# Key statistics of a cross attention: the mean of a head's projection as a column of turned weights

### What does this kernel compute?

```python
H, D = 8, 128
f_k = layer_norm(ctx, ln_g, ln_b) @ w_in.T          # per head: 128 elements
kn = jnp.linalg.norm(f_k, axis=-1)
cosine_sim = dots / (qn[..., :, None] * kn[..., None, :])
k_var = jnp.var(f_k, axis=-1, ddof=1)
k_ratio = 2.0 * jnp.minimum(k_var, 1.0) / (k_var + 1.0)
```

### Which lines change?

The 128 columns of each head's weights are turned by an orthogonal matrix: column 0 of the head becomes the sum of its columns divided by the root of 128, and every other column is shifted by one and the same vector, `wshift`. The sum of squares of a head's projection stays what it was, and the square of its column 0 is the mean's share of it. ScalarE writes that square to `msq` (8 elements per tile, four in each of two PSUM banks, 128 columns apart). The products with `wbar_parts`, the reduction to `msum` and two of GpSimd's operations go away, and bank 0 is used by the turned rows alone. The turned weights are made once, in the memory of Y, and are split into `w_hi` and `w_lo` from there. The order of the rest of the work is kept. The diff, without the lists of signals at its head:

```diff
@@ -227,12 +227,10 @@
         XT_lo = kp_f[:, 2 * NQ * P:4 * NQ * P].rearrange("p (a n) -> p a n", a=2)
         w_hi = kp_f[:, 4 * NQ * P:4 * NQ * P + H * D]
         w_lo = kp_f[:, 4 * NQ * P + H * D:4 * NQ * P + 2 * H * D]
-        wbar_hi = kp_f[:, 4 * NQ * P + 2 * H * D:4 * NQ * P + 2 * H * D + H]
-        wbar_lo = kp_f[:, 4 * NQ * P + 2 * H * D + H:4 * NQ * P + 2 * H * D + 2 * H]
-        wbar_parts = kp_f[:, 4 * NQ * P + 2 * H * D:4 * NQ * P + 2 * H * D + 2 * H]
         maskT_f = maskT[:, :, :].rearrange("p a n -> p (a n)").bitcast(F32)
         sq = maskT_f[:, 0:2 * H * D].rearrange("p (a n) -> p a n", a=2)
         Y = view([NQ, H * D])
+        w_turned = Y[:, 0, :]
         T0 = 640
         tri = view([T0 + P])
         t4 = view([B, P])
@@ -242,7 +240,8 @@
         krstd = sb("krstd", [P, NQ])
         ss = sb("ss", [P, 2, NQ, H])
         kw = sb("kw", [P, 2, NQ, H])
-        msum = sb("msum", [P, 2, NQ, H])
+        msq = sb("msq", [P, 2, NQ, H])
+        wshift = sb("wshift", [P, H])
         kt1 = sb("kt1", [P, NQ, H])
         kt2 = sb("kt2", [P, NQ, H])
         kr = sb("kr", [P, 2, NQ, 32])
@@ -690,24 +689,18 @@
 
                 G = b * QUADS + c
                 c2 = c % 2
-                pool.wait_ge(*at("msum", G + 1))
+                pool.wait_ge(*at("ssum", (G + 1) * NQ))
                 if G > 0:
                     pool.wait_ge(*at("kr", G))
-                pool.tensor_tensor(kt1[:, :, :], msum[:, c2, :, :], msum[:, c2, :, :], ALU.mult) \
+                pool.tensor_tensor(kt2[:, :, :], ss[:, c2, :, :], msq[:, c2, :, :], ALU.subtract) \
                     .then_inc(mark("k_ratio"), 1)
-                pool.wait_ge(*at("k_ratio", G * 4 + 1))
-                pool.tensor_scalar(kt1[:, :, :], kt1[:, :, :], -1.0 / D, None, ALU.mult).then_inc(mark("k_mean2"), 1)
-                pool.wait_ge(*at("k_mean2", G + 1))
-                pool.wait_ge(*at("ssum", (G + 1) * NQ))
-                pool.tensor_tensor(kt2[:, :, :], kt1[:, :, :], ss[:, c2, :, :], ALU.add) \
-                    .then_inc(mark("k_ratio"), 1)
-                pool.wait_ge(*at("k_ratio", G * 4 + 2))
+                pool.wait_ge(*at("k_ratio", G * 3 + 1))
                 pool.tensor_scalar(kt1[:, :, :], kt2[:, :, :], 1.0 / (D - 1), 1.0, ALU.mult, ALU.add) \
                     .then_inc(mark("k_ratio"), 1)
-                pool.wait_ge(*at("k_ratio", G * 4 + 3))
+                pool.wait_ge(*at("k_ratio", G * 3 + 2))
                 pool.tensor_scalar(kt2[:, :, :], kt2[:, :, :], D - 1.0, 2.0 / (D - 1), ALU.min, ALU.mult) \
                     .then_inc(mark("k_ratio"), 1)
-                pool.wait_ge(*at("k_ratio", G * 4 + 4))
+                pool.wait_ge(*at("k_ratio", G * 3 + 3))
                 pool.wait_ge(*at("k_inv", G + 1))
                 if not (static(b) and G == 0):
                     pool.wait_ge(*at("a_ps", (G - 1) * NQ))
@@ -842,13 +835,14 @@
                 if not (isinstance(b, int) and t < 2):
                     act.wait_ge(*at("ssum", b * KT + (t - 1)))
                 if j == 0 and not (static(b) and b * QUADS + c < 2):
-                    act.wait_ge(*at("k_ratio", (b * QUADS + c - 2) * 4 + 2))
+                    act.wait_ge(*at("k_ratio", (b * QUADS + c - 2) * 3 + 1))
                     act.wait_ge(*at("k_norm", b * QUADS + c - 1))
                 for h in range(H):
-                    ins = act.activation(sq[:, j % 2, h * D:(h + 1) * D],
-                                         PS[:, 1 + 2 * (j % 2) + h // 4, h % 4 * D:(h % 4 + 1) * D], ACT.Square,
-                                         accum_out=ss[:, c % 2, j, h:h + 1])
-                ins.then_inc(mark("ssum"), 1)
+                    act.activation(sq[:, j % 2, h * D:(h + 1) * D],
+                                   PS[:, 1 + 2 * (j % 2) + h // 4, h % 4 * D:(h % 4 + 1) * D], ACT.Square,
+                                   accum_out=ss[:, c % 2, j, h:h + 1])
+                act.activation(msq[:, c % 2, j, :].rearrange("p (a h) -> p a h", a=2),
+                               PS[:, 1 + 2 * (j % 2):3 + 2 * (j % 2), 0:512:D], ACT.Square).then_inc(mark("ssum"), 1)
 
             def step(b, c, prev, cur, nxt):
                 G0 = b * QUADS + c
@@ -873,9 +867,8 @@
                     act.activation(tri[:, 0:T0 - T_COL], PS[:, 5, 0:T0 - T_COL], ACT.Copy)
                     act.activation(tri[:, T0 - T_COL:T0 + P], PS[:, 6, 0:T_COL + P], ACT.Copy).then_inc(mark("a_ev"), 1)
 
-            act.wait_ge(*at("wT", 2))
-            act.activation(w_hi, wT[:, W_IN:W_IN + H, :].rearrange("p h d -> p (h d)"), ACT.Copy) \
-                .then_inc(mark("w_hi"), 1)
+            act.wait_ge(*at("w_turned"))
+            act.activation(w_hi, w_turned, ACT.Copy).then_inc(mark("w_hi"), 1)
             xt(0, 0)
             phase_a(act, step)
 
@@ -1142,13 +1135,6 @@
             def step(b, c, prev, cur, nxt):
 
                 G0 = b * QUADS + c
-                if cur:
-                    dve.wait_ge(*at("mean_ps", G0 + 1))
-                    if not (static(b) and G0 < 2):
-                        dve.wait_ge(*at("k_ratio", (G0 - 2) * 4 + 1))
-                    dve.tensor_reduce(out=msum[:, c % 2, :, :],
-                                      in_=PS[:, 0, 0:2 * NQ * H].rearrange("p (n a h) -> p n h a", n=NQ, a=2),
-                                      axis=AX.X, op=ALU.add).then_inc(mark("msum"), 1)
                 if prev:
                     dve.wait_ge(*at("k_norm", G0))
                     ch(dve.reciprocal(kw[:, (c - 1) % 2, :, :], kw[:, (c - 1) % 2, :, :]))
@@ -1158,7 +1144,7 @@
                 if nxt:
                     norm_rows(b, c + 1)
                 if prev:
-                    dve.wait_ge(*at("k_ratio", (G0 - 1) * 4 + 3))
+                    dve.wait_ge(*at("k_ratio", (G0 - 1) * 3 + 2))
                     dve.reciprocal(kt1[:, :, :], kt1[:, :, :]).then_inc(mark("k_inv"), 1)
                     scaled(b, c - 1, 2)
                     scaled(b, c - 1, 3)
@@ -1178,11 +1164,15 @@
             dve.tensor_reduce(out=wbar[:, :], in_=wT[:, W_IN:W_IN + H, :], axis=AX.X, op=ALU.add) \
                 .then_inc(mark("wbar"), 1)
             dve.wait_ge(*at("wbar"))
-            ch(dve.tensor_copy(wbar_hi, wbar[:, :]))
-            dve.tensor_tensor(wbar_lo, wbar[:, :], wbar_hi.bitcast(F32), ALU.subtract)
+            root = float(D) ** 0.5
+            ch(dve.scalar_tensor_tensor(wshift[:, :], wbar[:, :], -1.0 / root, wT[:, W_IN:W_IN + H, 0],
+                                        ALU.mult, ALU.add))
+            ch(dve.tensor_scalar(wshift[:, :], wshift[:, :], 1.0 / (root - 1.0), None, ALU.mult))
+            turned = w_turned.rearrange("p (h d) -> p h d", h=H)
+            ch(dve.tensor_tensor(turned, wT[:, W_IN:W_IN + H, :], bc(wshift[:, :].unsqueeze(2), [P, H, D]), ALU.add))
+            dve.tensor_scalar(turned[:, :, 0], wbar[:, :], 1.0 / root, None, ALU.mult).then_inc(mark("w_turned"), 1)
             dve.wait_ge(*at("w_hi"))
-            dve.tensor_tensor(w_lo, wT[:, W_IN:W_IN + H, :].rearrange("p h d -> p (h d)"), w_hi.bitcast(F32),
-                              ALU.subtract).then_inc(mark("wbar_lo"), 1)
+            dve.tensor_tensor(w_lo, w_turned, w_hi.bitcast(F32), ALU.subtract).then_inc(mark("w_lo"), 1)
             ch(dve.memset(kr[:, :, :, :], 0.0))
             dve.memset(kr[:, :, :, H:H + 1], 1.0).then_inc(mark("kr_set"), 1)
             norm_stats(0, 1)
@@ -1627,8 +1617,6 @@
             def turn_x(G1, c1):
 
                 pe.wait_ge(*at("k_x", G1 + 1))
-                if not isinstance(G1, int) or G1 > 0:
-                    pe.wait_ge(*at("msum", G1))
                 for j in range(NQ):
                     ins = turn(PS[:, 0, j * P:(j + 1) * P], X[:, c1 % QUADS * NQ + j, :])
                 ins.then_inc(mark("xt_ps"), 1)
@@ -1674,11 +1662,6 @@
                 if cur:
 
                     pe.wait_ge(*at("xt_lo", G0 + 1))
-                    for n in range(NQ):
-                        hi, lo = (a[:, c % 2, n * P:(n + 1) * P] for a in (XT_hi, XT_lo))
-                        mm(PS[:, 0, 2 * n * H:2 * (n + 1) * H], hi, wbar_parts, True, False)
-                        ins = mm(PS[:, 0, 2 * n * H:(2 * n + 1) * H], lo, wbar_hi, False, True)
-                    ins.then_inc(mark("mean_ps"), 1)
                     project(b, c, 0)
                     project(b, c, 1)
                 if prev:
@@ -1695,7 +1678,7 @@
                     sums(b, c - 1, 3)
 
             turn_x(0, 0)
-            pe.wait_ge(*at("wbar_lo"))
+            pe.wait_ge(*at("w_lo"))
             phase_a(pe, step)
```

More of the change, by code:

```diff
@@ L32 @@
     "dve": [
-        "wbar", "wbar_lo", "ln0_var", "ln0", "ln0b_var", "xq", "q_mean", "small_cp", "q_ss", "qratio",
+        "wbar", "w_turned", "w_lo", "ln0_var", "ln0", "ln0b_var", "xq", "q_mean", "small_cp", "q_ss", "qratio",
         "covsum", "meanx", "cov_ss", "feats", "wp_var", "h1", "h1T", "wp_logit", "coef8", "coef",
@@ L51 @@
```

(2 more changed lines are left out.)

### What does the profiler show before the change?

The page is one execution under the profiler, slowest core; times in us unless marked ns, Lnnn a source line. Parts: engine busy times, 40 slices in busy tenths (PEclk is TensorE's granted clock), DMA queues, the critical chain, the costliest instruction groups (busy, mean ns, idle before and its releaser), DMA issues.

```text
span 781.6 us, 20154 instructions
## 1 busy us (share of the span) xinstructions
PE 682.2 (87%) x7696; PEld 483.4 (62%) x7696; DVE 521.7 (67%) x1374; ACT 401.1 (51%) x1381; POOL 142.8 (18%) x210
## 2 busy tenths in 40 slices
PE   4899999999898976699858999999999954749997
PEld 3677777777667665499724555555555532238886
DVE  5577878778658464623367989898898625575554
ACT  2877778777653314344213666666666632023331
POOL 5122424225421011200011111111120001300000
PEclk9999999999999977599957999999999985969999
DMA  6200110202414030267240175355561041002200
GB/s 175 56 16 3 36 35 11 60 0 70 166 24 49 1 108 1 54 155 128 41 107 1 22 104 97 49 77 97 69 75 24 3 127 35 1 27 63 72 0 14
DMA packets 39389, 43.99 MB, mean 56 GB/s; under 512 B 7819, under 2 KB 33302, under 8 KB 37014
## 3 DMA queue, kind: packets, MB, share of 16 engines
q1 hardware_dynamic: 39318, 43.02, 26.4%
HBM read 25.71 MB, written 0.26 MB: 33 GB/s over the span
## 4 chain that ended last, share of the span: by engine, by line
PE 78%; DVE 11%; issue 5%; ACT 3%; POOL 1%; DMA 1%; POOLq 0%; SPq 0%; DVEq 0%
PE banks L1603 71%; PE banks L1606 6%; ACT sb_maskT L848 1%; DVE sb_xn L1077 1%; POOL sb_rstd L671 1%; DVE sb_arena L1238 1%; DVE sb_arena L471 1%; DVE sb_stats L1064 1%; DMA sb_rows<-in_L_xattn_ln_b 1%; DVE sb_qss L1220 1%; PE banks L1860 1%; DVE sb_arena L1138 0%; DVE sb_a_all L1196 0%; DVE sb_xn L1445 0%; POOL sb_arena L471 0%
## 5 line engine op out<-in xcount | busy, mean ns | idle before, releaser
L1603 PE MATMUL banks<-sb_kp 128*128 128x512 f32 (+1 forms) x704 | 172.0, 387 | 4.6 <-DVE sb_kp L1131 2.9
L1002 ACT ACTIVATE sb_w<-banks 128x1024 f32<-128x1024 f32 x128 | 131.1, 1025 | 83.5 <-PE banks L1603 83.0
L848 ACT ACTIVATE sb_maskT<-banks 128x128 f32<-128x128 f32 x512 | 132.9, 330 | 26.5 <-PE banks L1603 26.5
L1603 PEld LDWEIGHTS banks<-sb_kp 128*128 128x128 f32 x704 | 120.5, 195 | 30.7 <-issue 6.0
L848 ACT ACTIVATION_READ_ACCUMULATOR sb_maskT<-banks 128x1 f32 x512 | 124.5, 263 | 0.0
L1603 PE MATMUL banks<-sb_arena 128*32 128x256 f32 (+5 forms) x2160 | 104.7, 310 | 17.4 <-DVE sb_arena L471 6.6
L1603 PEld LDWEIGHTS banks<-sb_arena 128*32 128x32 f32 (+1 forms) x2160 | 73.3, 116 | 53.8 <-issue 32.1
L1445 DVE CUSTOM_DVE_ANT_0 sb_arena<-banks,sb_a_all 128x512 f32<-128x512 f32 x128 | 88.4, 690 | 24.2 <-PE banks L1603 24.1
L1445 DVE CUSTOM_DVE_ANT_0 sb_xn<-banks,sb_a_all 128x512 f32<-128x512 f32 x128 | 87.8, 686 | 0.0
L1603 PE MATMUL banks<-sb_w,sb_vaug 128*9 128x128 f32 x2048 | 80.4, 275 | 0.6 <-ACT sb_w L1002 0.6
L1138 DVE TENSOR_TENSOR sb_arena<-sb_arena,sb_kw 128x1024 f32<-128x1024 f32 x64 | 75.5, 1221 | 1.9 <-DVE sb_kw L1154 0.7
(11 more groups left out here) (294 smaller groups left out, 987.3 us busy)
## 6 DMA issues: line engine op xcount, KB each, us to landing
sb_kp<-sb_ctxT_hi SPq DMA_DIRECT2D x64, 128.0 KB, 4.3
sb_ctxT_hi<-in_ctx SPq DMA_DIRECT2D x16, 256.0 KB, 3.6
sb_arena<-in_ctx SPq DMA_DIRECT2D x16, 256.0 KB, 4.5
sb_w<-in_L_ffn_w SPq DMA_DIRECT2D x16, 256.0 KB, 3.8
sb_kp<-sb_ctxT_lo SPq DMA_DIRECT2D x32, 128.0 KB, 4.5
sb_w<-in_L_ffn_w SPq DMA_DIRECT2D x8, 512.0 KB, 3.5
sb_ctxT_lo<-in_mask_Bx1xSxS_ik SPq DMA_DIRECT2D x1, 1024.0 KB, 5.1
sb_mask_x<-in_mask_Bx1xSxS_ik SPq DMA_DIRECT2D x1, 1024.0 KB, 7.6
```

The lines of the kernel that those rows point to most:

```text
L848: ins = act.activation(sq[:, j % 2, h * D:(h + 1) * D], PS[:, 1 + 2 * (j % 2) + h // 4, h % 4 * D:(h % 4 + 1) * D], ACT.Square, accum_out= ...
L1002: act.activation(pexp[:, t % 2, :], PS[:, 2 * (t % 2):2 * (t % 2) + 2, :] .rearrange("p a n -> p (a n)"), ACT.Exp, scale=float(D) ** -0.5) \
L1603: return pe.matmul(dst, lhsT, rhs, start=start, stop=stop, skip_group_check=True)
```

### What were the times without the change?

| what | us |
|---|---|
| median of 3 runs | 782.73 |
| the profiled execution's own time | 783.27 |
| its span in the profile | 781.6 |
| TensorE busy over the span | 682.2 (87%) |
| VectorE busy | 521.7 (67%) |
| ScalarE busy | 401.1 (51%) |
| GpSimd busy | 142.8 (18%) |
| TensorE busy, 74 to 122 us (key stage) | 48.00 of 48.00 |
| VectorE, ScalarE, GpSimd busy, same stretch | 38.18, 37.15, 17.14 |

### What was expected?

The prediction took TensorE as busy throughout the key stage, with a ring of ScalarE, VectorE and TensorE after the change. 782.7 - 7.5 (fifteen quads) + 1.5 (start) = 776.7, stated as 777.0 us, range 773.0 to 781.0.

### Faster or slower?

Change in run time: -0.86%.

The changed kernel takes 777.0 us (median of 20 runs, 775.02 to 781.71), the kernel before beside it 783.48 (20 runs, 781.12 to 787.71): a ratio of 0.9914, interval 0.9899 to 0.9929. That is 6.5 us, 0.86%.

The account below looks back on a forecast made before the run.

Parts of the forecast that it names:

- TensorE's time for the products: Key stage, each quad: the eight small mean products hold 1.06 us, which leaves TensorE's chain.
- The wait that takes part of it back: Key stage, before a quad's sums: TensorE arrives at 115.86, Y at 116.40, so it waits 0.54 us.
- that ring: Key stage after the change: a quad is held by ScalarE, VectorE and TensorE in turn; gain about 0.5 us per quad.
- the added square: ScalarE, key stage: one more square of 8 elements per tile, without accumulator read, estimated at 0.15 us.
- The number of quads: Key stage: about 0.5 us gained in each of fifteen quads, 7.5 us in all.
- The start: Before the key stage's steady quads: longer preparation of weights, less the first quad's dropped means, net about +1.5 us.
- the turn of the weights: Kernel start: w_hi copy (1.06), one full-size addition like the 1.22 us of w_lo, three small ones (0.2 each): 2.9 us.
- what comes back: First quad: its mean products, now gone, give back 1.1 us or a bit more.
- The way to slower: ScalarE, key stage: a square scattered over two banks costs 0.6 us, about 790 us; chance of over 1% slower 0.06.

### Why was the prediction right?

The forecast was 777.0 us, within 773 to 781, and the changed kernel took 777.0. The main cause, stated outright: the key stage was one unbroken run of TensorE, and eight small products per quad of four tiles held 0.91 us of it. With these products alone put back into the changed kernel it took 786.07 us instead of 777.0 (ratios 1.0043 and 0.9914 to the kernel before), and a quad went from 11.53 back to 12.11 us. The mechanism was right: time freed on TensorE, part of it lost to a wait for Y, and a start that pays. That the time agrees to the tenth is luck. The forecast counted 5.7 us down from 782.73, a median of three runs; over 20 runs the kernel before took 783.48, and the gain is 6.5. And several terms were off and cancelled:

- **TensorE's time for the products.** Forecast 1.06 us per quad, measured 0.91 (from a step's start to its first sums, 3.86 us before and 2.95 in an undelayed quad after). The forecast took the 2.72 us from the step's start to the first square and subtracted the 1.66 that a projection is busy; without the products that square comes 1.83 behind the start, since the busy time of a merged row is not the distance to its consumer. A comparison of like with like gives 0.89. The Trainium skill, "TensorE: Matmul & The Clock Gate", section "LDWEIGHTS (loading the stationary operand)", puts a weight load at its number of columns divided by 1.2 ns, 107 ns for 128 columns; by that rule eight would be an estimated 0.85 us. The traces agree nearly: 0.91 / 8 is 114 ns per product of 8 or 16 columns, each with a load of its own of 128 columns, and the run of weight loads at the head of a step lasts 3.50 us for 20 loads before and 2.60 us for 12 after.
- **The wait that takes part of it back.** The forecast named the right mechanism: without the products TensorE arrives ahead of Y, which comes behind ScalarE's squares, a square root and VectorE, and the quad is then held by that ring. Its size was off: 0.54 us forecast. The quad lost 0.58 us where TensorE alone would have given 0.9, so 0.3 was taken back. With ScalarE's copy of the turned rows moved behind the squares of tile 2, which takes those squares out of the ring (they no longer wait for the turn), a quad took 11.21 us in place of 11.53: the 0.3 is that ring. The mis-sized term was mainly the added square, estimated at 0.15 us per tile, two of them in the ring: ScalarE's next square came only 0.06 later, and with the added squares left out a quad was still 11.44.
- **The number of quads.** A gain of 0.5 for fifteen quads was forecast, 7.5 us. It was 0.58 for thirteen, 7.6. The first quad is held by ScalarE and the slow start, and in the last full step TensorE waits 1.87 us (0.48 before) for Y behind VectorE's normalisation of the queries, which gives 0.5 back.
- **The start.** Forecast: 2.9 us for the turn of the weights, 1.1 or a bit more returned by the first quad's products, net 1.5. Both parts are on the path. With the weights not turned the first projection started at 14.04 instead of 17.51 us; 0.6 of these 3.5 is a transfer that landed earlier in that profile, so the turn costs 2.9 against that start. Against the kernel before it is 2.7, since two small operations fell away there. The mis-sized term was what comes back. With the eight products put back alone the third quad's step began 1.9 us later than without them, of which 0.2 is again the transfer: 1.7 returned. So small products cost more at the start than later: in the kernel before, VectorE's reduction behind the first eight began 1.88 us after the first of them (14.67 to 16.55), and 1.19 in a later quad (113.06 to 114.25), at a granted clock of 1.00 both times. Why is not shown. Net 1.0, and 0.15 for a later transfer, are the 1.1 of the table.
- **The way to slower** (an added square of 0.6 us, 790 us) did not happen: scattered over two PSUM banks the square moved ScalarE's next one by 0.06 us.

Summed from the profiles: +1.1 at the start, -7.6 in the quads, +0.5 in the last step: about -6.0 us. The medians moved by 6.5, and the interval of the ratio, 5.6 to 7.9 us, holds both.

### What carries over to other kernels?

Where one engine runs without a gap, count what a removed piece gives by the distance between the same two events with it and without it, and then look for the next thing that must arrive: here a third of the freed time went into a wait for a ring over two other engines that had 0.6 us of slack. That ring was shortened by the order of two pieces of work on the engine in its middle, with no instruction added: twelve quads took 2.9 us less, and the last step gave 1.1 of it back. Four launches (773.98 us) are too few to show what is left of it in the whole kernel's time, but such a reordering is worth trying together with a change that frees the busiest engine. Before two profiles are subtracted, look for the first row that a transfer released: here it had shifted one start against the other by 0.6 us, which looked like a cost of the change. Work that an auxiliary stage (here the queries) puts once between two pieces of the pipeline is hidden only as long as the pipeline is slow.

### What was not expected of the hardware?

After the last square root TensorE is idle for 2.3 to 2.5 us, and the sums that follow are the same in all kernels. In some profiles the granted clock falls at the end of that time: in the kernel before just as TensorE's work resumed at 212.57 (1.00 from 212.0 to 212.5 us, 0.60 from 212.5 to 213.5), with the weights not turned just before it did at 203.23 (0.94 from 202 to 203, 0.50 from 203 to 204). The kernel before and the kernel after in their stretches, each from just before the first of the last sums (windows: us, busy time and count of each engine, granted clock, DMA share, GB/s):

```profile
212.50:215.00 2.50, 2.43 (x36) 1.67 (x40) 2.50 (x5) 0.00 (x0) 1.14 (x2) 0.54 0.00 0
215.00:219.00 4.00, 4.00 (x105) 2.88 (x97) 3.74 (x8) 0.00 (x0) 0.10 (x1) 0.86 0.02 4
```

```profile
206.70:209.20 2.50, 2.44 (x64) 1.79 (x64) 2.50 (x4) 0.00 (x0) 1.13 (x2) 1.00 0.03 7
209.20:213.20 4.00, 3.73 (x80) 2.76 (x80) 3.73 (x8) 1.19 (x3) 0.33 (x2) 1.00 0.00 0
```

0.54 is close to the lower of the two levels (1.2 GHz), 1.00 the upper (2.4). 36 products ran where 64 ran at full clock, and from the last square root to the copy of the banks it took 8.5 us before and 7.2 after. This is the 1.26 us of the two spans that no term explains. It does not go with the change: the clock fell as well in the profiles with the square left out (0.69) and with the weights not turned (0.50), where the same stretch took 8.4 and 8.3 us, and it stayed at 1.00 with ScalarE's copy moved and with the eight products back, 7.2 each. With one profile per kernel it stays open what decides it. Over whole launches the clock varies too: of the 13 launches of the kernel before beside the experiments, the shortest span, 779.1 us, had a mean granted clock of 0.933 and the longest, 786.0 us, 0.923. For a sum of a few microseconds, the two profiled spans should be corrected for such a stretch before their difference is explained.

Also new was the cost of small work behind accumulating squares: a square of 8 elements per partition out of two banks takes 0.24 us by its row and moves the next instruction by 0.06. The square root behind it starts 0.68 us after the last square of 128 elements (111.50 to 112.18), and without an added square, in the kernel before, it was 0.69 (113.49 to 114.18): the last thing waited for was then the reading of the accumulator.
